# Shared expert's down product with weights stationary and tokens moving, turned back by transposes

**Profiler page.** The page is one execution under the profiler, slowest core; times in us unless marked ns, Lnnn a source line. Parts: engine busy times, 40 slices in busy tenths (PEclk is TensorE's granted clock), DMA queues, the critical chain, the costliest instruction groups (busy, mean ns, idle before and its releaser), DMA issues.

```text
span 817.1 us, 17299 instructions
## 1 busy us (share of the span) xinstructions
PE 786.6 (96%) x6106; PEld 664.4 (81%) x6107; DVE 479.0 (59%) x1028; ACT 419.6 (51%) x1109; POOL 442.6 (54%) x533
## 2 busy tenths in 40 slices
PE   8899999999999999999999999999999997999994
PEld 6778888888888888888888888888889986888873
DVE  3677656656565665656566565567776444455552
ACT  5555555555555555555555555555654333455651
POOL 3566656565565656556565656655500711566663
PEclk9999999999999999999999999999999999999997
DMA  8370000000000000000000000000061314812211
GB/s 288 130 211 19 2 20 2 19 3 15 18 0 18 0 18 2 17 18 0 18 0 18 2 19 1 2 1 2 1 282 68 92 50 180 315 29 32 35 15 18
DMA packets 18800, 40.48 MB, mean 50 GB/s; under 512 B 2396, under 2 KB 14180, under 8 KB 17732
## 3 DMA queue, kind: packets, MB, share of 16 engines
q1 hardware_dynamic: 15428, 36.23, 13.0%
q0 software_dynamic: 3184, 3.30, 2.5%
q10 hardware_dynamic: 144, 0.37, 0.2%
HBM read 32.06 MB, written 8.16 MB: 49 GB/s over the span
## 4 chain that ended last, share of the span: by engine, by line
PE 88%; DVE 3%; issue 2%; ACT 2%; DMA 2%; POOL 2%; DVEq 0%; POOLq 0%; ACTq 0%
PE ps L619 11%; PE ps L751 11%; PE ps L606 10%; PE ps L721 9%; PE ps L697 8%; PE ps L904 7%; PE ps L735 6%; PE ps L591 6%; PE ps L854 5%; PE ps L915 4%; PE ps L625 4%; PE ps L811 4%; PE ps L611 1%; PE ps L923 1%; DMA out<-y_out,idx 1%
## 5 line engine op out<-in xcount | busy, mean ns | idle before, releaser
L515 POOL TENSOR_TENSOR probs<-probs,rinv 100x722 f32<-100x722 f32 x128 | 178.4, 1393 | 197.5 <-DVE rinv L1266 197.4
L1255 DVE TENSOR_REDUCE nmax<-ps 100x2 f32<-100x722 f32 x128 | 116.3, 909 | 116.8 <-PE ps L697 116.5
L999 ACT ACTIVATE probs<-ps,nmax 100x361 f32<-100x361 f32 x256 | 141.5, 559 | 66.2 <-DVE nmax L1255 66.2
L965 ACT ACTIVATE v_sb<-ps 121x512 f32<-121x512 f32 x96 | 57.3, 598 | 163.4 <-PE ps L625 163.4
L751 PE MATMUL ps<-ident,probs 100*121 100x100 f32 x768 | 106.4, 275 | 0.0
L751 PEld LDWEIGHTS ps<-ident,probs 100*121 100x121 f32 x768 | 95.3, 186 | 7.9
L1277 DVE COPY pT<-ps 121x600 f32<-121x600 f32 x128 | 98.3, 768 | 2.5 <-PE ps L751 2.3
L563 POOL TENSOR_TENSOR w_up_lo<-w_ex,w_up_hi 128x1408 fp32r<-128x1408 f32 x16 | 53.5, 3342 | 55.9 <-DMA out<-x_sb 27.1
L721 PEld LDWEIGHTS ps<-pT,v_sb 121*64 121x64 f32 x1536 | 67.6, 137 | 16.6 <-issue 15.9
L721 PE MATMUL ps<-pT,v_sb 121*64 121x100 f32 x1536 | 80.0, 253 | 0.4 <-ACT v_sb L965 0.3
L1266 DVE RECIPROCAL rinv<-rsum 100x2 f32<-100x2 f32 x128 | 21.3, 166 | 98.9 <-ACT probs L999 98.5
(11 more groups left out here) (182 smaller groups left out, 1904.7 us busy)
## 6 DMA issues: line engine op xcount, KB each, us to landing
w_ex<-experts SPq DMA_DIRECT2D x7, 2176.0 KB, 13.8
y_raw<-ylay SPq DMA_DIRECT2D x15, 364.0 KB, 3.1
xs_dram<-zeros SPq DMA_DIRECT2D x1, 2838.0 KB, 19.6
w_sh<-experts SPq DMA_DIRECT2D x1, 2176.0 KB, 9.3
xs<-xs_dram SPq DMA_DIRECT2D x16, 129.0 KB, 2.1
out<-x_sb SPq DMA_DIRECT2D x4, 400.0 KB
w_sh<-wkv SPq DMA_DIRECT2D x3, 512.0 KB, 8.2
x_sb<-x SPq DMA_DIRECT2D x3, 400.0 KB
```

Source lines behind the costliest of these rows:

```text
L515: pool.tensor_tensor(probs[:, buf, :, 0:LKV], probs[:, buf, :, 0:LKV], rinv[:, buf, :].unsqueeze(2).broadcast_to([LQ, 2, LKV]), ALU.mult). ...
L999: last = act.activation(probs[:, buf, h, 0:LKV], ps_s[:LQ, h, 0:LKV], ACT.Exp, bias=nmax[:, buf, h:h + 1], scale=1.0, accum_out=rsum[:, bu ...
L1255: dve.tensor_reduce(nmax[:, buf, :], ps_s[:LQ, :, 0:LKV], AX.X, ALU.max, negate=True).then_inc(nmax_ready, 1)
```

**Starting point.**

| what | before |
|---|---|
| time, median of 3 | 819.7 us (818.82 to 819.85) |
| profiled execution, its own time | 818.86 us |
| span of its profile | 817.1 us |
| TensorE matmul busy | 786.6 us (96%) |
| VectorE busy | 479.0 us (59%) |
| ScalarE busy | 419.6 us (51%) |
| GpSimd busy | 442.6 us (54%) |
| share of TensorE in the chain that ended last | 88% |
| of it the shared down product (L854) and the up blocks (L811) | 5% and 4% of the span |

**Reference program.**

```python
# x: (16, 100, 256); cross attention first, then the mixture-of-experts layer:
def _swiglu(h, w1, w2, w3):
    return jax.nn.silu(h @ w1.T) * (h @ w3.T) @ w2.T
shared_out = _swiglu(x, sw1, sw2, sw3)               # C = 256, I = 704
probs = sigmoid(clip(x @ router_w.T + routing_bias)) # one of E = 7 experts per token
...
total_weight = clip(0.5 + topk_probs + 1e-8, 0.5, 2.0)
return 0.5 / total_weight * shared_out + switched / total_weight
x = x + _xattn(_layernorm(x), ctx)
x = x + _ffn(_layernorm(x))                          # x is the residual, too
```

**Patch.** The down product's operands change places: a 128 x 128 block of the weights is stationary and 400 tokens move, for each of two halves (`side`) of the 256 columns, so 36 matmuls write the transposed result to two banks. ScalarE copies each half to SBUF (`yT`), and TensorE transposes it back, eight transposes a chunk, after the second up block of the next chunk; in the last chunk right behind the down product. VectorE's four accumulations of a chunk move behind the third product of the next chunk.

```diff
             def shared_down(c):
-                for j in range(CHB):
-                    if past(c, 0) or j > 1:
-                        pe.wait_ge(xacc_ready, c * CHB + j - 1)
+                if past(c, 0):
+                    pe.wait_ge(xacc_ready, c * CHB)
+                for side in range(2):
                     parts = [(h, w, m) for m in range(IC) for h, w in ((h_lo, w_hi_row), (h_hi, w_lo_row), (h_hi, w_hi_row))]
                     for i, (h, w, m) in enumerate(parts):
                         rows = 128 if m < IC - 1 else IR
-                        if j == 0 and i % 3 == 0:
+                        cols = slice(CC * W13 + m * C + side * 128, CC * W13 + m * C + side * 128 + 128)
+                        if side == 0 and i % 3 == 0:
                             pe.wait_ge(h_ready, c * IC + m + 1)
-                        last = pe.matmul(ps[:LQ, 4 + j % 2, 0:C], h[:rows, m, j * LQ:(j + 1) * LQ],
-                                         w[:rows, CC * W13 + m * C:CC * W13 + (m + 1) * C], start=i == 0, stop=i == len(parts) - 1)
-                    last.then_inc(down_ready, 1)
+                        last = pe.matmul(ps[:, 4 + side, 0:CHN], w[:rows, cols], h[:rows, m, :], start=i == 0, stop=i == len(parts) - 1)
+                    last.then_inc(yT_in_psum, 1)
+
+            def transpose_down(c):
+                pe.wait_ge(yT_ready, 2 * c + 2)
+                if not more_chunks(c, 2):
+                    pe.wait_ge(xsT_ready, 1)
+                for j in range(CHB):
+                    for side in range(2):
+                        at = j % 2 * C + side * 128
+                        last = pe.transpose(ps[:LQ, DOWN_BANKS[j // 2], at:at + 128], yT[side][:, j * LQ:(j + 1) * LQ], ident[:])
+                    if j % 2:
+                        last.then_inc(down_ready, 2)
...
                     for m in range(1, IC):
                         shared_up(c, m)
+                        if m == 1:
+                            transpose_down(c - 1)
                 if more_chunks(c):
                     shared_up(c + 1, 0)
                 shared_down(c)
                 if not past(c, 0):
                     count_tokens()
+                if not more_chunks(c):
+                    transpose_down(c)
...
# ScalarE, round_h
                 if m == 0 and past(c, 0):
-                    act.wait_ge(down_ready, c * CHB)
+                    act.wait_ge(yT_in_psum, 2 * c)
# ScalarE, at the end of shared_chunk(c)
+                for side in range(2):
+                    act.wait_ge(yT_in_psum, 2 * c + side + 1)
+                    act.activation(yT[side], ps[:, 4 + side, 0:CHN], ACT.Copy).then_inc(yT_ready, 1)
...
# VectorE
             def shared_acc(c, j):
                 b = c * CHB + j
-                dve.wait_ge(down_ready, b + 1)
-                dve.scalar_tensor_tensor(row_of(b), ps[:LQ, 4 + j % 2, 0:C], cs[:, bass.ds(b, 1)], row_of(b), ALU.mult, ALU.add).then_inc(xacc_ready, 1)
+                dve.wait_ge(down_ready, b - b % 2 + 2)
+                dve.scalar_tensor_tensor(row_of(b), ps[:LQ, DOWN_BANKS[j // 2], j % 2 * C:(j % 2 + 1) * C], cs[:, bass.ds(b, 1)], row_of(b), ALU.mult, ALU.add).then_inc(xacc_ready, 1)
...
# VectorE: chunk 0's four accumulations now stand after rest_of_h(1, 2), ahead of the positions;
# those of chunks 1 and 2 stand in the next chunk:
             def shared_chunk(c):
                 rest_of_h(c, 0)
                 for m in range(1, IC):
                     shared_h(c, m)
+                    if m == 2:
+                        shared_accs(c - 1)
                 if more_chunks(c):
                     mult_h(c + 1, 0)
-                for j in range(CHB):
-                    shared_acc(c, j)
+                if not more_chunks(c):
+                    shared_accs(c)
```

More of the change, by code:

```diff
@@ L33 @@
 AHEAD = 2
+DOWN_BANKS = (6, 4)
 V_BANKS = (7, 4)
@@ L182, in build @@
         h_lo = sb("h_lo", [128, IC, CHN], F32R)
+        yT_0 = sb("yT_0", [128, CHN])
         shared.close()
@@ L221, in build @@
         silu_c = hT_flat[:, H_RAW + 2 * CHN:H_RAW + 3 * CHN]
+        yT = (yT_0[:], hT_flat[:, H_RAW + 3 * CHN:H_RAW + 4 * CHN])
         h_rt = hT_flat[:, 0:I]
@@ L268, in build @@
             "xsT_in_psum", "xsT_ready", "rgu_in_psum", "rsilu_ready", "rh_ready", "rhT_in_psum", "rhT_ready", "ry_in_psum", "idx_ready", "ry_ready"))
+        yT_in_psum, yT_ready = (sem(n) for n in ("yT_in_psum", "yT_ready"))
         rw_hi_ready, rw_split, rw_split_last, xsT_hi_ready = (sem(n) for n in ("rw_hi_ready", "rw_split", "rw_split_last", "xsT_hi_ready"))
@@ L1485, in _ @@
             mult_h(1, 0)
-            shared_acc(0, 0)
             top_prob(2, KNOWN, B)
@@ L1490, in _, with shared_accs @@
             split_x(2)
-            for j in range(1, CHB):
-                shared_acc(0, j)
+            def shared_accs(c):
+                for j in range(CHB):
+                    shared_acc(c, j)
             dve.wait_ge(prefix_ready, 1)
@@ L1513, in _ @@
             rest_of_h(1, 2)
+            shared_accs(0)
             upto, ranks = cum[:, 0], cum[:, 1]
@@ L1541, in _ @@
             dve.tensor_copy(pos[:], pos_f).then_inc(pos_ready, 1)
-            shared_acc(1, 0)
             over = cmp[:].rearrange("p a b -> p (a b)")[0:1, 0:NTX * E].rearrange("p (t e) -> p t e", t=NTX)
@@ L1549, in _ @@
             dve.tensor_copy(tiles_used[:], end_tile[0:1, E - 1:E]).then_inc(tiles_known, 1)
[L1551 to L1554, removed]
+            split_x(3)
             def shared_chunk(c):
```

**Effect.** The kernel needs nearly the same time, 0.23% less.

The changed kernel takes 817.63 us (median of ten, 816.78 to 820.36) against 819.69 us (818.82 to 820.98) before: 2.1 us less, ratio 0.9977 with a 95% interval of 0.9967 to 0.9987. The profiled execution's span is 815.8 us, 1.3 us less than before.

What follows compares the result with a forecast made beforehand. TensorE limits the shared stage until the scatter and reload of the first gathered tile do; 4 us remain there, the last chunk gives about -0.5 us, together 3.5 us gained: 816.2 us, range 813.0 to 819.6.

Steps and rivals of the forecast that it cites:

- The price of the new block: Shared-expert down block: 36 matmuls with 400 moving columns at 0.188 us, 6.8 us, so 2.9 us less per chunk.
- Transposes: Shared-expert stage: eight added transposes cost about 1.1 us per chunk, priced from 0.81 us for six.
- Net per chunk: Shared-expert stage: shorter down block less added transposes gains 1.8 us per chunk while TensorE is the limit.
- TensorE early at the scatter: After the third down block: TensorE is 6.5 us early and waits some 2.5 us for the first gathered tile.
- The scatter began: GpSimd's scatter after the second chunk's up blocks: moves up at most 1.8 us, taken as 1 us.
- the forecast's 4.0 us: At the first gathered tile: what remains of TensorE's 6.5 us lead after waiting some 2.5 us.
- The last chunk: Last chunk: 2.9 us shorter down block against 3.0 us serial end and moved accumulations, in all about -0.5 us.
- the moved accumulations: Last chunk: the previous chunk's four accumulations, moved among its products on VectorE, cost some tenths of a us more.
- The forecast's way to be slower: Accumulations delay scatter 1.9 us, last chunk waits for VectorE: 1.1 gained against 4.4, about 823 us; slower 0.09.

**Why the prediction was right in direction and range and too high in its gain.**

The forecast was 816.2 us, 3.5 us gained, within 813.0 to 819.6; measured are 817.63 us, 2.1 us gained. Its missing step was in the last chunk. That the time fell inside the range owes something to luck: up to the routed stage (the experts' own matmuls, behind the shared ones) the profile shows a gain of 0.8 us, and another 0.6 us of its span come from code ahead of the shared stage that did not change.

**The main cause.** The 36 matmuls with 400 moving tokens are cheaper than 72 with 256 moving columns, 7.16 against 9.68 us a block, but in the profile what the first three chunks gain is lost again before the last chunk's product: only the last chunk's own 1.1 us reach the routed stage. That was shown by making the parts alone. With only the last chunk changed the kernel took 817.78 us against 819.35; with only the first three changed 821.05 against 819.60. From the last product to the routed stage the new form takes 7.53 us and the old one 8.60, and up to that product the first three chunks in new form came out 0.3 us behind the old.

**Where the first three chunks' gain went.** Counted from the first down product, TensorE finishes the third block 4.5 us earlier than before, VectorE takes the first gathered tile 3.2 us earlier, the first `h_lo` of the last chunk (the low part of its product, which VectorE forms) ends 0.5 us earlier, and the last one is ready 0.3 us later. The largest loss, 2.8 us, is a collision of two engines that the forecast did not see. The change puts two copies ahead of ScalarE's rounding of the first routed expert's weights, copies that wait for the down product; so GpSimd's subtraction for these weights began at 660.02 us instead of 657.80 us, met VectorE's subtraction of `h_lo`, and that took 3.57 instead of 0.57 us. Holding GpSimd back until VectorE was done made this stretch 2.6 us shorter, and the kernel took 816.19 us; making the two meet in the old kernel cost it 4.7 us, some 3 us by the long `h_lo` and 1.6 us by slower matmuls behind it. The copies are only part of it: with the rounding put ahead of them GpSimd met VectorE all the same, 0.9 us of the stretch came back (the kernel took 818.78 us), and the rest did not, because VectorE's work on the first tile had moved up into GpSimd's old time.

**The collision was there to be read before the change.** In the routed stage of the kernel before, GpSimd's subtraction for the second tile meets VectorE's, and that takes 2.97 us, while its like for the first tile took 1.63 us alone:

```profile
688.10 3.16 POOL L563 TENSOR_TENSOR w_up_lo<-w_ex,w_up_hi 128x1408 fp32r<-128x1408 f32 x1 [27.10 <-DMA out<-x_sb]
...
689.78 2.97 DVE L1577 TENSOR_TENSOR w_up_lo<-w_ex,w_up_hi 128x1408 fp32r<-128x1408 f32 x1
```

**The price of the new block** was put at 6.8 us, 36 times 0.188 us as in the up blocks. It measured 7.16 us: matmuls with 64 weight rows stand between those with 128, and at each of the three changes within a block two distances are 0.26 to 0.29 us instead of 0.18. Transposes were put at 1.1 us a chunk and took 0.87. Net per chunk 1.6 us, forecast 1.8. In the timeline of the changed kernel:

```profile
651.38 0.34 PE L860 MATMUL ps<-h_hi,w_hi 128*128 128x400 f32 x1
651.65 0.44 PE L860 MATMUL ps<-h_lo,w_hi 64*128 64x400 f32 x1
651.94 0.34 PE L860 MATMUL ps<-h_hi,w_lo 64*128 64x400 f32 x1
```

**TensorE early at the scatter** was right as a mechanism: the forecast had TensorE reach the first gathered tile before the scatter and the reload had brought it, 6.5 us early, and wait 2.5 us there. It was 4.5 us early and waited 1.34 us. Three shorter blocks and two sets of transposes give 5.8 us; 0.7 us of the rest are longer waits of TensorE for products behind VectorE's accumulations, 1.1 us in the second and third chunk against 0.4 before, and 0.6 us were not traced. The scatter began 0.8 us earlier, put at 1 us, but its sixteen issues took 0.6 us longer, so the reload began only 0.2 us earlier. That is why 3.2 of the forecast's 4.0 us were there when the first tile was read; why the issues took longer stays open.

**The last chunk** was put at -0.5 us and came out at -2.5 us. The -0.5 us do not follow from the terms named for it: 2.9 us saved, 3.0 us of copy, transposes and accumulations where 0.48 us stood, and some tenths give about nothing. The eight transposes of the third chunk, 0.87 us, which TensorE now does among the last chunk's up blocks, had no term. In the trace the shorter block behind the last product saves 3.46 us (7.97 to 4.51), and the serial copy, transposes and accumulations take 3.02 us where 0.63 us stood. Between the first and the last `h_lo` 0.8 us are lost; the moved accumulations, put at some tenths, stand there in the chain with 1.57 us, but no run moved them alone. The collision, 2.8 us, had no term at all. The forecast's way to be slower was that the moved accumulations delay the tokens' positions and the scatter, and that the last chunk waits for VectorE's products instead of TensorE. The first half did not happen, as the scatter began earlier; the second did: between those two `h_lo` the chain now runs through VectorE and ScalarE alone, where 4.60 us of TensorE's matmuls stood before.

**What stays open.** The stretch to the routed stage is 0.8 us shorter in the profile and to the third tile 0.6 us, the span 1.3 us and the median 2.1 us, with an interval of about 1.1 to 2.7 us. 0.6 us of the span stand ahead of the shared stage, in unchanged code, and the execution profiled before was itself 0.8 us below its kernel's median, the changed one 0.1 us. How much of the median is such drift wasn't separated. Executions of one kernel differ by more than the gain: with only the first three chunks changed and GpSimd held back they took from 816.88 us, at a mean granted clock of 0.989, to 821.68 us at 0.983.

**What to carry to other kernels.**

Swapping the operands so that the long dimension moves saved 26% of a block here, near what count and price of the matmuls said, but the saving counts only as far as the next wait that does not move: here the scatter and VectorE's products. When a copy is added to an engine's queue, look at what stands behind it there and which engine's work it releases; here GpSimd's subtraction began 2.8 us later, counted from the first down product, and VectorE's work had moved up to meet it; 2.8 us were lost. Where an instruction takes longer than its like in the old trace, as VectorE's 2.97 against 1.63 us here, look which engine runs beside it: a change that moves either of them can bring about the same meeting elsewhere. Where the gain of a last stage stands alone, as in the last chunk here, making that part alone may give the whole of it.

**What the runs showed of the hardware.**

A subtraction of GpSimd and one of VectorE with both operands in SBUF (on-chip memory) did not run side by side: `h_lo` took 3.57 us behind GpSimd's and 0.57 us alone, and GpSimd's took 4.25 us behind VectorE's `w_up_lo` and 3.2 us alone. With GpSimd's started earlier, even VectorE's copy of two elements a row took 2.18 instead of 0.17 us. An accumulation with one operand in PSUM (TensorE's result banks) was not held, as the kernel before shows while GpSimd's runs from 657.80 to 661.01 us:

```profile
658.85 0.48 DVE L1481 SCALAR_TENSOR_TENSOR x_sb<-ps,small,x_sb 100x256 f32<-100x256 f32 x1 [1.98 <-PE ps L854]
```

The Trainium skill, page "SBUF — State Buffer", section "Who interferes with whom", says that a VectorE instruction with two SBUF inputs contends with a GpSimd instruction that reads SBUF. By the same section of the Trainium skill whichever issues first keeps the shared ports for its whole length. A VectorE copy can contend too, by the same section of the Trainium skill, when it runs in a mode that takes both of VectorE's port pairs. The traces agree, by the numbers above, that the two subtractions contend and that the later one waits for the earlier to end; that the copy waited they show too, not in which mode it ran.

Idle time of TensorE had a price of its own in some places. After 3.29 us idle in the old kernel made to collide the granted clock fell to 0.50, 1.2 GHz, and 24 matmuls took 6.20 us instead of 4.60; after 2.09 us idle in the changed kernel the up blocks kept 2.4 GHz. The length of the idle time alone did not decide it: with the last chunk put back TensorE waited only 1.49 us for the first gathered tile, and the granted clock was 0.50 from 660 to 663 us all the same, while after 1.34 us at that place in the changed kernel it stayed at 1.00.
